# Attention scores by native fp32 matmuls in four row tiles, from separate even-head and odd-head copies

**Profiler page.** The page is one execution under the profiler, slowest core; times in us unless marked ns, Lnnn a source line. Parts: engine busy times, 40 slices in busy tenths (PEclk is TensorE's granted clock), DMA queues, the critical chain, the costliest instruction groups (busy, mean ns, idle before and its releaser), DMA issues.

```text
span 210.1 us, 3232 instructions; the slowest of 8 cores (206.2 to 210.1 us)
## 1 busy us (share of the span) xinstructions
PE 183.3 (87%) x1024; PEld 105.5 (50%) x1024; DVE 104.4 (50%) x213; ACT 104.1 (50%) x192; POOL 30.4 (14%) x84
## 2 busy tenths in 40 slices
PE   7499993399797999989699999999999889898994
PEld 3166551253543558546255444434434466554883
DVE  3056654134676288475965777650211659454000
ACT  2044224048488569452178676768782128431510
POOL 8600121005217110001001000010000400004000
PEclk9879999559999999999999999999999999999999
DMA  7993046708000002554710550900000000000001
GB/s 166 186 374 155 2 142 118 176 27 152 8 8 9 5 3 81 142 82 144 131 23 0 146 210 3 291 11 2 3 0 0 0 0 3 0 3 0 0 0 50
DMA packets 9558, 15.01 MB, mean 71 GB/s; under 512 B 616, under 2 KB 4904, under 8 KB 9544
## 3 DMA queue, kind: packets, MB, share of 16 engines
q1 hardware_dynamic: 9544, 14.82, 27.2%
HBM read 11.18 MB, written 3.41 MB: 69 GB/s over the span
## 4 chain that ended last, share of the span: by engine, by line
PE 62%; DVE 14%; DMA 13%; ACT 5%; issue 3%; SPq 1%; POOL 1%; DVEq 0%; ACTq 0%; POOLq 0%
PE PV L685 12%; PE PS L503 11%; PE PS L646 8%; DMA QK<-q_rows 7%; PE PS L618 6%; PE PS L508 5%; DVE na L868 4%; DMA xT<-in_xT 4%; PE PS L575 3%; PE PS L564 3%; PE PS L630 3%; DMA q_rows<-parts 3%; PE PS L696 2%; PE PS L513 2%; PE PS L601 2%
## 5 line engine op out<-in xcount | busy, mean ns | idle before, releaser
L797 ACT ACTIVATE prob<-PS 128x512 f32<-128x512 f32 x64 | 36.5, 598 | 15.6 <-PE PS L646 13.4
L868 DVE TENSOR_REDUCE na<-PS 128x1 f32<-128x1024 f32 x24 | 28.9, 1222 | 10.8 <-PE PS L618 10.8
L685 PE MATMUL PV<-prob,Vst 128*32 128x256 f32 (+2 forms) x352 | 32.0, 440 | 1.3 <-DVE prob L842 0.9
L646 PE MATMUL PS<-Qh,QK 128*128 128x512 f32 x64 | 26.2, 442 | 0.0
L618 PE MATMUL PS<-QK,Qh 128*128 128x512 f32 x64 | 21.8, 425 | 3.9 <-DVE na L868 2.3
L795 ACT ACTIVATE prob<-PS 77x512 f32<-77x512 f32 x32 | 17.4, 589 | 12.8 <-PE PS L650 12.4
L726 ACT ACTIVATE parts<-PS,first 128x512 fp32r<-128x512 f32 (+2 forms) x12 | 7.0, 592 | 24.6 <-PE PS L503 24.6
L998 POOL CAST mp<-na 128x8 fp32r<-128x8 f32 (+1 forms) x24 | 4.6, 190 | 99.4 <-issue 52.0
L601 PE MATMUL PS<-Kc,QK 128*128 128x154 f32 x64 | 10.9, 299 | 8.5 <-DMA QK<-q_rows 8.2
L869 DVE TENSOR_REDUCE na<-PS 128x4 f32<-128x308 f32 x32 | 13.5, 468 | 9.3 <-PE PS L601 8.9
L696 PE MATMUL PS<-quiet 128*128 128x512 bf16 x60 | 16.9, 417 | 1.2 <-DVE quiet L900 1.2
(11 more groups left out here) (85 smaller groups left out, 251.5 us busy)
## 6 DMA issues: line engine op xcount, KB each, us to landing
q_rows<-parts SPq DMA_DIRECT2D x6, 256.0 KB
QK<-q_rows SPq DMA_DIRECT2D x4, 384.0 KB, 5.9
k_rows<-parts SPq DMA_DIRECT2D x6, 256.0 KB
QK<-k_rows SPq DMA_DIRECT2D x4, 384.0 KB, 5.7
late<-in_late SPq DMA_DIRECT2D x5, 256.0 KB, 4.8
xT<-in_xT SPq DMA_DIRECT2D x2, 512.0 KB, 8.5
X<-in_x SPq DMA_DIRECT2D x2, 512.0 KB, 10.2
xT<-in_w SPq DMA_DIRECT2D x2, 512.0 KB, 5.0
```

What stands on the lines that cost most here:

```text
L646: return mm(ps.rearrange("p (s t) -> p s t", s=2), QK[kt // TPB][:, pair, kt % TPB * P:(kt % TPB + 1) * P], Qh1[:, :, pair, :], start=True ...
L685: ins = mm(out, weight, moving, start=(kt == 0), stop=(k != 1 or kt == KT - 1))
L797: ins = act_fn(prob1[:, u % 2, 2 * n:2 * n + 2, :].rearrange("p h t -> p (h t)"), ps, ACT.Exp, scale=SCALE)
L868: return vec.tensor_reduce(dst[:, h % 2, h // 2, i:i + 1], ps, AX.X, ALU.max, negate=True)
```

**Timings so far.**

| what | before |
|---|---|
| time, median of 3 runs | 215.0 us (214.25 to 217.15) |
| span of the profiled execution, slowest core | 210.1 us (cores 206.2 to 210.1) |
| TensorE matmuls, busy | 183.3 us (87%) |
| VectorE busy | 104.4 us (50%) |
| ScalarE busy | 104.1 us (50%) |
| GpSimd busy | 30.4 us (14%) |
| self-attention scores L646, 64 of 128x512 | 26.2 us |
| self-attention maxima's scores L618, 64 of 128x512 | 21.8 us |
| restacking L575 | 14.6 us |
| cross-attention scores L650, 32 | 13.0 us |
| maxima's scores L601, 64 of 128x154 | 10.9 us |
| values L685, 352 | 32.0 us |
| exponentials L797 and L795 | 36.5 us (598 ns each) and 17.4 us (589 ns) |
| maxima on VectorE L868, 24 of 128x1024 | 28.9 us (1222 ns each) |

**Task.**

```python
# layer 0: cross-attention on the context
Q = x @ Wq + bq;  K = ctx @ Wk + bk;  V = ctx @ Wv + bv          # 16 heads of 16
x = softmax(Qh @ Kh.T / 4) @ Vh + x
# layer 1: self-attention, cross-attention, feed-forward
q, k, v = split(layernorm(x) @ sa_in_w.T + sa_in_b)
x = x + softmax(qh @ kh.T / 4) @ vh @ sa_out_w.T + sa_out_b
x = x + cross_attention(layernorm(x), ctx)
x = x + gelu(layernorm(x) @ w1.T + b1) @ w2.T + b2
```

**Patch.** Queries and keys are kept in fp32, in 32-row groups: four heads (the even ones or the odd ones of a chunk of 128 dimensions) fill one layout z, with 16 rows of a head and one row for the maximum in each group. ScalarE writes the even heads' copy and VectorE the odd heads' copy of every projection, with a per-partition scale of 1 or 0. A score matmul takes one 32-row group, so four heads take four row tiles; a block (`tiles`) interleaves the pieces of two tiles of maxima with two tiles of scores. The splits, selection matmuls, DRAM trip, the bands, and GpSimd's splitting of the maxima go. A score block takes two of the three score banks. Self-attention goes in 16 steps of two key tiles. Cut to its core:

```diff
+def heads_of(z):
+    c, s = divmod(z, 2)
+    return [c * NHEAD + 2 * j + s for j in range(QUAD)]
...
+    plan = [("warm", "start", 8), ("k0", 0), ("k0", 1), ("warm", "q0", 3), ("q0", 0, 0), ("q0", 0, 1)]
+    plan += both0(0) + both0(1) + [("q0", 1, 0), ("rows0", 0)] + both0(2) + [("q0", 1, 1), ("rows0", 1), ("v0",), ("rows0", 2)]
+    for u in range(UNITS0):
+        plan += max0(u + AHEAD0, 1) + [("s0", u, 0)] + max0(u + AHEAD0, 0) + [("s0", u, 1)]
+        plan += [("pv0", u - 1)] if u else []
+        plan += [("rows0", u + AHEAD0)] if u + AHEAD0 < UNITS0 else []
+        plan += [("out0", u - 1), ("x1", u - 1)] if u else []
...
+    for n in range(STEPS1 + 1):
+        z, kp = divmod(n, KPAIRS)
+        done = ahead[n] if n < len(ahead) else None
+        if n < STEPS1:
+            plan += (max1(*done, 1) if done else []) + [("s1", n, 0)]
+            plan += (max1(*done, 0) if done else []) + [("s1", n, 1)]
...
+        if n:
+            plan += [("pv1", n - 1)]
...
-        QK = [sb(f"QK{n}", [P, PAIRS, BLK], F32R) for n in range(NB)]
-        Qh1 = sb("Qh1", [P, 2, PAIRS, OWN], F32R)
-        Kc = sb("Kc", [P, HEADS * CTX], F32R)
+        K0 = sb("K0", [P, NQUAD, CTXP])
+        Q0 = sb("Q0", [P, NQUAD, SEQ])
+        K1 = sb("K1", [P, NQUAD, SEQ])
+        Q1 = sb("Q1", [P, NQUAD, OWN])
...
+            if kind in SCORES:
+                SCORE_NO[w] = len(SCORE_NO)
+                BANKS[w] = [RING + (sbank + n) % SBANKS for n in range(PAIR)]
+                sbank += PAIR
+                FREED[w] = [holder[n] for n in BANKS[w] if n in holder]
+                for n, b in enumerate(BANKS[w]):
+                    holder[b] = (exp_done, PAIR * SCORE_NO[w] + n + 1)
...
+            def piece(w, x, cuts):
+
+                kind, u, h = w[0], w[1], w[-1]
+                for n in range(PAIR):
+                    j = h * PAIR + n
+                    r = slice(j * GROUP, (j + 1) * GROUP)
+                    ps = PS[:, BANKS[w][n], :]
+                    if kind == "max0":
+                        tb, z = divmod(u, NQUAD)
+                        t0 = tb * BLK + x * P
+                        ins = mm(ps[:, x * CTX:(x + 1) * CTX], Q0[r, z, t0:t0 + P], K0[r, z, 0:CTX], start=True, stop=True)
+                    elif kind == "s0":
+                        tb, z = divmod(u, NQUAD)
+                        size = BLK // cuts
+                        t0 = tb * BLK + x * size
+                        ins = mm(ps[0:CTX, x * size:(x + 1) * size], K0[r, z, 0:CTX], Q0[r, z, t0:t0 + size], start=True, stop=True)
+                    elif kind == "max1":
+                        _kind, z, i, tb, _h = w
+                        size = BLK // cuts
+                        t0 = tb * BLK + x * size
+                        ins = mm(ps[:, x * size:(x + 1) * size], Q1[r, z, i * P:(i + 1) * P], K1[r, z, t0:t0 + size],
+                                 start=True, stop=True)
+                    else:
+                        z, kp = divmod(u, KPAIRS)
+                        t0 = (kp * 2 + x) * P
+                        ins = mm(ps[:, x * OWN:(x + 1) * OWN], K1[r, z, t0:t0 + P], Q1[r, z, :], start=True, stop=True)
+                return ins
+
+            def tiles(a, b):
+
+                if a:
+                    before_tile(a)
+                before_tile(b)
+                cuts = TPB if "max0" in (a and a[0], b[0]) else 1 if b[0] == "s0" else 2
+                for x in range(cuts):
+                    if a:
+                        ins = piece(a, x, cuts)
+                        if x == cuts - 1:
+                            ins.then_inc(side_done, 1)
+                    ins = piece(b, x, cuts)
+                ins.then_inc(st_done if b[0] in SCORES else side_done, 1)
...
+                    for n in range(PAIR):
+                        j, ps = h * PAIR + n, PS[:, BANKS[w][n], :]
+                        if k == 0:
+                            ins = act_fn(prob0[0:CTX, u % 2, j, :], ps[0:CTX, :], ACT.Exp, scale=SCALE)
+                        else:
+                            ins = act_fn(prob1[:, u % 2, j, :], ps, ACT.Exp, scale=SCALE)
+                        ins.then_inc(exp_done, 1)
```

More of the change, by code:

```diff
@@ L45 @@
 NHEAD = P // HD
[L46 to L50, removed]
+GROUP = P // QUAD
+PAIR = 2
+EVEN, ODD = 0, 1
+MAXROW = (HD, 0)
 VCOLS = 32
-CHUNKS = 4
 KT = SEQ // P
+KPAIRS = KT // 2
 UNITS0 = NB * NQUAD
-UNITS1 = NQUAD * KT
-MAXES1 = QUAD * OT
+STEPS1 = NQUAD * KPAIRS
 RING, SBANKS = 4, 3
-LATE0 = 6
+AHEAD0 = 3
+LEAD1 = 4
 LAG2 = 2
-LEAD1 = 5
-C_BQ0, C_BK0, C_SAQ, C_SAK, C_CQ, C_CK, C_G1, C_B1, C_G2, C_B2, C_G3, C_B3, C_SAV, C_CV, C_F1 = range(0, 30, 2)
@@ L65 @@
-C_ONES, C_SIDE, C_SIDE_ONES = C_F1 + FC, C_F1 + FC + 1, C_F1 + FC + 3
-C_HEAD = C_SIDE_ONES + 2
+C_QA, C_KA, C_QB, C_KB = range(0, 16, 4)
+C_CQ, C_CK, C_G1, C_B1, C_G2, C_B2, C_G3, C_B3, C_SAV, C_CV, C_F1 = range(16, 38, 2)
+C_SIDE = C_F1 + FC
+C_HEAD = C_SIDE + 2
 NCOLS = C_HEAD + NHEAD
-SEL_Q, SEL_K = 0, PARTS
 B_V0, B_SO, B_CO, B_F2 = range(4)
+def heads_of(z):
+    c, s = divmod(z, 2)
+    return [c * NHEAD + 2 * j + s for j in range(QUAD)]
 def make_plan():
[L87 to L98, removed]
-    last = UNITS0 - 1
[L100 to L136, removed]
@@ new lines, in make_plan @@
+    plan += [("k1", 1, 1), ("v1", 5)] + max1(0, 3, 0) + max1(0, 3, 1) + [("least1", 0), ("v1", 6), ("v1", 7), ("rows1", 0)]
+    ahead = [(z, m) for z in range(1, NQUAD) for m in range(NB * OT)]
+    for z, m in ahead[0:LEAD1 // 2]:
+        plan += max1(z, m, 0) + max1(z, m, 1)
+    ahead = ahead[LEAD1 // 2:]
+    more = {**{1 + n: [("fetch", "late", n)] for n in range(5)}, 6: [("fetch", "w1", 0)], 7: [("fetch", "w1", 1)],
+            8: [("fetch", "w2")], 11: [("v2",)], 12: [("k2", 0), ("mask", 0)], 13: [("k2", 1), ("mask", 1)]}
@@ new lines, in make_plan @@
+    for n in range(STEPS1 + 1):
[4 more added lines that the diff above has]
+            plan += (max1(*done, 0) if done else []) + [("s1", n, 1)]
+        if done and done[1] == NB * OT - 1:
+            plan += [("least1", done[0])]
+        if n:
+            plan += [("pv1", n - 1)]
+        if done and done[1] == NB * OT - 1:
+            plan += [("rows1", done[0])]
+        if kp == 0 and z:
+            plan += [("out1", z - 1)] if n < STEPS1 else []
+        plan += more.get(n, [])
@@ L163, with mates @@
 OUTS = ("out0", "out1", "out2")
-RESTACKS = ("rk0", "rq0", "rk1", "rq1")
-TO_ACT = ("v1", "v2", "t1", "up", "k2", "rk0", "rk1", "rq1")
-TO_DVE = SPLITS + ROWS + OUTS + ("v0", "max0", "max1", "half1", "s2", "o1", "o2", "down")
+TO_ACT = ("v1", "v2", "t1", "up", "k2")
+TO_DVE = SPREAD + ROWS + OUTS + MAXES + ("v0", "s2", "o1", "o2", "down")
 HALVES2 = 2
+def mates(plan):
+    out, n = {}, 0
+    while n < len(plan) - 1:
+        a, b = plan[n], plan[n + 1]
+        if a[0] in MAXES and b[0] in MAXES + SCORES and a[-1] != b[-1]:
+            out[b] = a
+            n += 1
+        n += 1
+    return out
+MATES = mates(PLAN)
+FIRST = set(MATES.values())
 def last_reader(w):
@@ L173, in last_reader @@
         return "dve" if w[1] >= NQUAD // 2 and w[2] else "act"
-    if w[0] in ("rq0", "q2", "ta1", "t2", "ta2", "t3"):
+    if w[0] in ("q2", "ta1", "t2", "ta2", "t3"):
         return "act" if w[-1] % 2 == 0 else "dve"
     return "act" if w[0] in TO_ACT else "dve" if w[0] in TO_DVE else None
[L179 to L199, removed]
 def tokens_of(w):
@@ L205, in tokens_of, with xattn_kernel @@
         return w[1] * BLK, BLK
[L206 to L211, removed]
+    return (0, CTXP) if w[0] == "k0" else (0, OWN)
+def xattn_kernel(nc, d_first, d_second, d_xT, d_wv0, d_x, d_saw, d_late, d_rows, d_w1, d_w2, d_out):
     ctx = ExitStack()
@@ L280, in xattn_kernel @@
         PV = ctx.enter_context(nc.psum_tensor("PV", [P, BLK], FP32))
-        in_first, in_second, in_sel, in_v0, in_b0, in_b, in_sa, in_late, in_w1, in_w2 = [
-            sem(f"in_{n}") for n in ("first", "second", "sel", "v0", "b0", "b", "sa", "late", "w1", "w2")]
+        in_first, in_second, in_v0, in_b0, in_b, in_sa, in_late, in_w1, in_w2 = [
+            sem(f"in_{n}") for n in ("first", "second", "v0", "b0", "b", "sa", "late", "w1", "w2")]
         in_xT, in_x = [[sem(f"in_{x}{n}") for n in range(NB)] for x in ("xT", "x")]
@@ L286, in xattn_kernel @@
         pool_zeroed, pool_step = sem("pool_zeroed"), sem("pool_step")
-        sel_zeroed, sel_ready = sem("sel_zeroed"), sem("sel_ready")
         side_done = sem("side_done")
         act_read, dve_read = sem("act_read"), sem("dve_read")
[L290 to L294, removed]
+        even_ready = sem("even_ready")
         least_ready = sem("least_ready")
-        mp_high, mp_ready = sem("mp_high"), sem("mp_ready")
         rows_in = [sem(f"rows_in{n}") for n in range(2)]
@@ L396, in xattn_kernel, with spread @@
         ZEROED = {name: n + 1 for n, name in enumerate(FILL)}
-        def rows_count(k):
-            _first, pairs, _t0, tiles = unit(k, 0)
-            return 2 * PARTS * pairs * tiles
```

(98 more changed lines are left out.)

331 lines of the change are left out of this document (110 added, 221 removed).

**Outcome.** The kernel now needs 43.9% more time.

The changed kernel took 310.6 us (median of 5 runs, 310.3 to 311.1) against 216.1 us for the kernel before, timed beside it (214.25 to 217.15): a ratio of 1.439, with a 95% interval of 1.429 to 1.449. In some executions the cores of one die show a lower granted clock and the time is some per cent longer: ratios leave these out, and every execution of the kernel with short readers, further down, was of that kind. The profiled executions, 309.1 and 210.1 us long, differ by 99.0 us.

What follows compares the result with a forecast made beforehand. The prediction took TensorE to bound most of the kernel, with the DRAM trip on the chain around 30 to 54 us; 215 - 16 freed + 2 self-attention + 11 cross-attention = 212 us, range 199 to 225 us.

Steps and rivals of the forecast that it cites:

- the sum: Whole kernel: 215 - 16 + 2 + 11 = 212 us.
- 1.05 us for a block: Self-attention: a score block of four row tiles, run side by side, takes about 1.05 us.
- 1.1 us for the values: Self-attention: the values of one step of two key tiles take 1.1 us.
- 1.4 us of loss in a cross-attention unit: Cross-attention: bank waits and later transposes cost about 1.4 us in each of eight units, 11 us lost.
- The forecast's unfavourable case: Weight loads or short instructions do not overlap: some 25 us more, about 237 us; half of this gives 224 us.
- each block would wait for the first exponential of the block before: Score blocks, taking two of three banks: each waits 0.60 us plus about 0.18 us of signals.
- 4.0 was forecast: Self-attention step of two key tiles: 1.05 + 0.78 + 1.05 + 1.1 = 4.0 us; 16 take 64 us.
- the self-attention took about 62 us before: Self-attention: about 62 us before (60 us stretch and its start) against 64 us after, 2 us lost.
- 16 us would be freed by the DRAM trip and the restacking: Path: of about 19 us of DRAM trip and 14.6 us of restacking matmuls, 16 us count as freed.
- The stretch between the attentions: Between cross-attention and self-attention: bound by VectorE's maxima as well, the restacks' leaving already counted; no term in the sum.

Runs made afterwards that it cites:

- short readers: Changed kernel with exponentials reading 64 of 512 columns and maxima 8 of 77 or 32 of 512: 248.2 us in one run, 263.6 to 264.5 in three.
- companions: Changed kernel plus the other two heads' matmuls, unread, beside every two-row-tile score block: median 299.3 us, ratio 1.388 to the kernel before.
- Whole-array zeros: Changed kernel plus three bf16 whole-array matmuls of zeros ahead of every score block: 283.8 to 291.5 us, ratio 1.335 to the kernel before.
- zeros in one row tile: Changed kernel plus the same three zero matmuls before each score block, each in one group of 32 rows: ratio 1.431 to the kernel before.
- the short evacuation: TensorE and ScalarE alone, blocks waiting for a ScalarE evacuation of 128 columns (about 0.3 us) in place of 512 (about 0.6 us); no kernel time.

**Why the prediction was wrong.**

The forecast was 212 us, within 199 to 225; the kernel took 310.6 us. The main cause of the 95 us: each score block of the changed kernel waits for a reader of its PSUM banks, and in this stop-and-go work in row tiles TensorE ran at half clock (1.2 GHz) for much of the run, while the new form of the scores saved no TensorE time that could have paid for it. The mean granted clock was 0.724 against 0.968; of the 99 us between the two profiled executions, 56 us are longer busy time of TensorE (239.6 against 183.3 us) and 43 us longer idle time.

The step that failed is the one that was not taken: all durations of the sum (1.05 us for a block, 1.1 us for the values, 1.4 us of loss in a cross-attention unit) were full-clock durations, and the clock was put at nothing; at half clock a late block of two row tiles took 2.03 to 2.08 us and the values 1.86 us. The forecast's unfavourable case looked for weight loads and short instructions that do not overlap. They overlap without loss: with TensorE alone, a round of four row tiles took 0.44 us, as long as one whole-array matmul. For the late self-attention, whose blocks have two row tiles, the mechanism is shown by two runs. In blocks of TensorE and ScalarE alone that wait about 0.70 us for an evacuation, the whole array and four row tiles kept a clock of 1.00 and two row tiles fell to 0.50 in the third block, from 1.13 to 2.08 us for the same eight instructions; without gaps two row tiles kept 1.00. And in the changed kernel itself, matmuls that nobody reads, put into the two unused row tiles of the late score blocks, brought the clock there from 0.50 to 1.00 and made the kernel 11 us faster, to 299.3 us, with all waits in place. That the gaps are the other half is shown by the run in which exponentials and maxima read only a few columns: the whole self-attention kept 1.00, TensorE's busy time fell from 239.6 to 196.6 us for the same work, and the kernel took 248 to 264 us.

For the cross-attention, which grew most for its length, two tiles against four is not the answer. Most of its blocks had four row tiles of 77 and 128 columns and stood at 0.50, and companions in the rest did not raise it. Whole-array zeros in the waits, and short readers in its first units, did bring 1.00; zeros in one row tile did not. So gaps and the filling of the array matter there too, but which blocks keep or regain the clock stays open. In the self-attention as well, steps with four row tiles ran at 0.50 from 158 to 173 us before the clock rose, and at 1.00 with the same waits for most of the time from 173 to 212 us.

Nor is the clock the whole loss: with whole-array zeros ahead of every score block, and a mean clock of 0.897, the kernel still took 284 us or more. The rest is the waits, the zeros themselves and the form of the scores, which with short readers still left 33 us or more above the kernel before.

The kernel before gave a hint that was not used: from 30 to 50 us, where TensorE was busy 12.96 of 20 us around the DRAM trip, the granted clock was 0.74:

```profile
30.00:50.00 20.00, 12.96 (x66) 7.60 (x65) 6.63 (x18) 8.04 (x15) 3.00 (x13) 0.74 0.54 124
```

The Trainium skill, "TensorE: Matmul & The Clock Gate", section "Part 1: The HAM clock gate", says that the clock is set by how busy TensorE has lately been. The traces agree in kind, as with waits cut short the clock rose from 0.50 to 1.00 in the late self-attention, but busy time was not enough to tell here: with zeros in one row tile the cross-attention stayed at 0.50 while TensorE was busy 18.95 of 20 us, and with whole-array zeros it had 1.00 at 16.87 of 20 us. The same page's section "Loop structure matters more than you think" says, of a loop whose next matmuls follow at once, that VectorE's copying of a result out of PSUM does not break the warm state. Here TensorE waited about 0.70 us for a copy by ScalarE; blocks of the whole array and of four row tiles kept 1.00 even so, and two row tiles fell to 0.50.

Point by point:

- That each block would wait for the first exponential of the block before was right. At full clock a self-attention step with maxima took 4.27 us, where 4.0 was forecast; a block took 1.2 us for 1.05, and the wait between two blocks 0.93 us for 0.78. With the exponentials and maxima cut to a few columns the kernel took at least 46 us less, which is the price of these waits with the clock that went with them.
- That the self-attention took about 62 us before was wrong: it was read from a 60 us window (110 to 170 us) whose last 11 us belong to the next stage. Its scores and values span about 54 us, and the step of the changed kernel had to be held against 3.4 to 3.8 us, and against 2.46 us where no maxima are left, not against 3.9 throughout. What row tiles save was judged by the busy times of the whole-array rows (26.2 us for 64 score matmuls, 0.41 us each): in a row of matmuls one of 512 columns stands on the chain with 0.23 us, and what a block of four row tiles does in 1.2 us at full clock took four of them, 0.9 us at that spacing and 1.13 us between two values steps. Two row tiles take as long as four for half the scores, 1.09 us a block and two blocks a step, so the late steps lost even at full clock: 3.6 us, with 0.40 us of waiting.
- That 16 us would be freed by the DRAM trip and the restacking was wrong in effect: the first values step came 6.7 us later, not earlier. Pairs of maxima tiles take all four banks of the side ring and wait for VectorE (1.52 us, then 0.81 us, on the chain), and the query projections ran at half clock (3.79 us in place of 1.73).
- The cross-attention's loss was forecast as 1.4 us a unit, 11 us. Its seven intervals between values steps grew from 27.6 to 62.1 us. With whole-array zeros a unit took 6.3 us at full clock, with short readers 5.2, in the changed kernel 8.7; before, the mean was 3.9 us. At full clock the loss was thus 1.3 us a unit with the waits cut short and 2.4 us with the zeros in them, so that 1.4 us was on the low side; the lower clock, put at nothing, added some 2.4 us or more to each.
- The stretch between the attentions was counted as neutral; it took 12.9 us more. Its granted clock was 0.79 where it was 1.00 before; how much of the 12.9 us this is was not measured.

How the 95 us divide exactly into clock and waits stays open, since each run that changed one moved the other. Shown directly for the clock are 13.5 us in five late self-attention steps (38.8 to 25.3 us with the companion matmuls), and 2.4 us a unit for five units of the cross-attention (8.7 to 6.3 us with whole-array zeros). That the rest of the growth in busy time is the clock as well is an inference from the same instructions lasting twice as long.

**What to carry to other kernels.**

Here row tiles were level with the whole array only with all four running together and no gap around them. Schedule them so that the readers of their banks are never waited for; filling all four tiles helped in one stage and not in another. Read the granted clock of every stretch before believing full-clock durations. Before replacing a form of matmul, take its cost from the spacing of its instructions on the chain, not from their mean duration (442 ns for the score matmuls here, against 0.23 us of spacing). A block that takes two banks of a ring of three, or four of four, ties TensorE to its reader. A longer score ring, which would loosen this, was not run.

**What the runs showed of the hardware that was not expected.**

- Four row tiles of 32 rows ran with no loss at all beside each other: 36 rounds of four fp32 matmuls of 256 columns in 15.82 us, against 15.81 us for 36 of the whole array. The Trainium skill, "TensorE: Matmul & The Clock Gate", section "Part 3: Packing small matmuls — row/col tiling", gives 3.07 times for four row tiles of 512 columns; in an unbroken stream it was 4.0 times here.
- The clock can be lost by a shape. With gaps of about 0.70 us and 1.13 to 1.15 us of work between them, two row tiles fell to 0.50 and four kept 1.00; with the short evacuation the same. Four row tiles are no safeguard: in the cross-attention, entered at half clock, they stayed at 0.50.
- At 0.50 it can stay although TensorE hardly idles: 18.95 busy of 20 us in the cross-attention with zeros in one row tile, most of it in row tiles.
- More matmuls made the kernel faster: 11 us by work that nobody reads.
